# Which engine fetches the last tile of an iteration: single rows by SP and ScalarE in every iteration

### What is the reference?

```python
def _rgcn_layer(x, W, b, src, dst, edge_type, num_nodes):
    xt = jnp.einsum('ni,rio->rno', x, W)
    msg = jax.nn.relu(xt[edge_type, src] + b)
    return jax.ops.segment_sum(msg, dst, num_segments=num_nodes)

x = x + gnn(layernorm(x))        # two such layers, W0, b0 and W1, b1
# ffn: fx = x W_fx + b_fx; weights = softmax((x W_x + b_x) W_slice / temp) per head;
# slice tokens = weights^T fx / norm; attention among the 64 tokens of a head;
# out = (weights attention) W_out + b_out
x = x + ffn(layernorm(x))
```

### What does the change do?

Every iteration from number 9 in layer one and from number 1 in layer two, but the last of each layer, now has its last tile fetched in single rows: rows 0 to 75 by SP, rows 76 to 127 by ScalarE. `carried` has two slots, used in turn, so the fetch for iteration i may begin when iteration i-2 has used its slot. Each (engine, layer, slot) has its own semaphore. ScalarE issues 16 rows (112 to 127) in one place of its iteration and 36 (76 to 111) in another. GpSimd gathers 31 tiles in each of these iterations. The list of row numbers has 48 entries of 128 instead of 24, and the integer iota moves into the space of `stage` to make room. Of the diff, declarations of shapes are left out, as is the same edit in GpSimd's layer one and the passing on of the new argument.

```diff
@@ -106,8 +106,9 @@
     ranks = len(BLOCKS_BY_RANK)
     early_tiles = sorted_groups * QUAD + HALVES * (ranks - QUAD)
     first_carried = staged + 1
-    carried1, carried2 = (iters - first_carried) // 2, iters // 2
-    row_batch = 32
+    pairs1, pairs2 = (iters - 1 - first_carried) // 2, (iters - 2) // 2
+    carried1, carried2 = 2 * pairs1 + 1, 2 * pairs2 + 1
+    sp_rows, row_batch = 76, 32
     assert first_carried % 2 == 1 and iters % 2 == 1
     assert HALVES * KEPT_STAGED * QUAD == blocks - 2 and sorted_groups <= full_groups
     assert tab_blocks * P * rels * P <= 1 << 24
...
@@ -165,8 +165,8 @@
         worst = sb("worst", [1, 1])
         flag = sb("flag", [1, 1], I32)
         dst_now = sb("dst_now", [P, TILES])
-        carried = sb("carried", [P, dim])
-        rows_by_tile = sb("rows_by_tile", [iters // 2, P], I32)
+        carried = sb("carried", [P, 2, dim])
+        rows_by_tile = sb("rows_by_tile", [iters - 1, P], I32)
         stage = sb("stage", [P, HALVES * FREE_STAGED * QUAD, dim])
         early_row = sb("early_row", [P, early_tiles], I32)
         given_row = sb("given_row", [P, sorted_edges], I32)
...
@@ -250,7 +251,8 @@
         s_x_again = sem("s_x_again")
         s_rows_stored = sem("s_rows_stored")
         s_rows_loaded = sem("s_rows_loaded")
-        s_carried = [[sem(f"s_carried{layer}_{half}") for half in range(2)] for layer in range(2)]
+        s_carried_sp = [[sem(f"s_carried_sp{layer}_{slot}") for slot in range(2)] for layer in range(2)]
+        s_carried_act = [[sem(f"s_carried_act{layer}_{slot}") for slot in range(2)] for layer in range(2)]
         s_w0 = [sem(f"s_w0_{c}") for c in range(banks)]
         s_w1 = sem("s_w1")
         s_wslot = [sem(f"s_wslot{s}") for s in range(out_slots)]
...
@@ -358,6 +360,19 @@
             view = table[0:tab_blocks * P * rels, :].rearrange("(k p r) o -> k p (r o)", p=P, r=rels)
             return view[k] if isinstance(k, int) else view[bass.ds(k, 1)].rearrange("a p n -> (a p) n")
 
+        def carry_rows(queue, engine, layer, tile, slot, first, last, semaphore):
+
+            table = (table1, table2)[layer]
+            for batch in range(first, last, row_batch):
+                end = min(batch + row_batch, last)
+                listed = bass.at_runtime_partition(rows_by_tile[0:1, batch:end], tile)
+                _, rows = nc.values_load_multi_w_load_instructions(
+                    listed, engines=[engine], min_val=0, max_val=tab_blocks * P * rels,
+                    skip_runtime_bounds_check_because="eight times a node and a relation, as the other gathers take them")
+                for p, table_row in enumerate(rows, batch):
+                    queue.dma_start(carried[p:p + 1, slot, :], table[bass.ds(table_row, 1), :]
+                                    ).then_inc(semaphore[layer][slot], 16)
+
         block = ctx.enter_context(nc.Block())
 
 
...
@@ -401,16 +416,10 @@
                     weights_dram[bass.ds(k, 1)].rearrange("a p n -> (a p) n")
                 sp.dma_start(view, weights).then_inc(s_w_stored, 16)
 
-            def carry_rows(layer, tile, first, last):
-
-                table = (table1, table2)[layer]
-                for batch in range(first, last, row_batch):
-                    listed = bass.at_runtime_partition(rows_by_tile[0:1, batch:batch + row_batch], tile)
-                    _, rows = nc.values_load_multi_w_load_instructions(
-                        listed, engines=[mybir.EngineType.SP], min_val=0, max_val=tab_blocks * P * rels,
-                        skip_runtime_bounds_check_because="eight times a node and a relation, as the other gathers take them")
-                    for p, table_row in enumerate(rows, batch):
-                        sp.dma_start(carried[p:p + 1, :], table[bass.ds(table_row, 1), :]).then_inc(s_carried[layer][p // (P // 2)], 16)
+            def fetch(layer, tile, slot, first=0, last=sp_rows):
+                if first == 0:
+                    sp.wait_ge(s_used[quads - 1], tile + layer * iters)
+                carry_rows(sp, mybir.EngineType.SP, layer, tile, slot, first, last, s_carried_sp)
 
             def free_weights(k):
                 sp.wait_ge(s_w_stored, (k + 1) * 16)
...
@@ -478,59 +487,59 @@
             sp.dma_start(w_x_sb, w_x.rearrange("(k p) n -> p k n", p=P)).then_inc(s_small, 16)
             load_w(w1, [s_w1] * banks)
             sp.wait_ge(s_sorted, 1)
-            odd_last = edge_row[:, 0:(iters - 1) * slots].rearrange("p (m s) -> p m s", s=2 * slots)[:, :, 2 * slots - 1]
+            last_columns = edge_row[:, 0:(iters - 1) * slots].rearrange("p (m s) -> p m s", s=slots)[:, :, slots - 1]
             with nc.allow_non_contiguous_dma("a column of 4-byte rows, once"):
-                sp.dma_start(carried_rows.rearrange("m p -> p m"), odd_last).then_inc(s_rows_stored, 16)
+                sp.dma_start(carried_rows.rearrange("m p -> p m"), last_columns).then_inc(s_rows_stored, 16)
             sp.wait_ge(s_rows_stored, 16)
             sp.dma_start(rows_by_tile[:, :], carried_rows).then_inc(s_rows_loaded, 16)
             sp.wait_ge(s_rows_loaded, 16)
             sp.wait_ge(s_flag, 1)
             general = sp.value_load(flag[0:1, 0:1], min_val=0, max_val=1)
             with sp.If(general == 0):
-
-                def carry_half(layer, tile, half, uses=None):
-                    if uses is not None:
-                        sp.wait_ge(s_used[quads - 1], uses)
-                    carry_rows(layer, tile, half * P // 2, (half + 1) * P // 2)
-
-                def carry_tile1(m, load=None):
-                    for half in range(2):
-                        first_use = isinstance(m, int) and m == 0
-                        carry_half(0, m + first_carried // 2, half,
-                                   None if half or first_use else m * 2 + first_carried)
-                        if load and half:
-                            load()
-                        n = m * 2 + (first_carried - 2 + half)
+                kept = x[P - OFFSET:P - OFFSET + (blocks - 2) * P, :].rearrange("(k b p) d -> k p b d", b=4, p=P)
+
+                def load_kept(i):
+                    for h in range(HALVES):
+                        sp.wait_ge(s_used[h * half_quads], staged + 2)
+                    sp.dma_start(res_slots[:, bass.ds(i * (4 * dim), 4 * dim)].rearrange("p (b d) -> p b d", b=4),
+                                 kept[bass.ds(i, 1)].rearrange("a p b d -> (a p) b d")).then_inc(s_x_again, 16)
+
+                def carry_pair1(m, loads):
+                    for ahead in range(1, 3):
+                        fetch(0, m * 2 + (first_carried + ahead), ahead % 2)
+                        if loads and ahead == 2:
+                            load_kept(m)
+                        n = m * 2 + (first_carried - 2 + ahead)
                         store_table(n + tab_blocks, n, 0, table2)
 
                 with sp.Fori(0, first_carried - 2) as n:
                     store_table(n + tab_blocks, n, 0, table2)
-                carry_tile1(0)
-                for h in range(HALVES):
-                    sp.wait_ge(s_used[h * half_quads], staged + 2)
-                kept = x[P - OFFSET:P - OFFSET + (blocks - 2) * P, :].rearrange("(k b p) d -> k p b d", b=4, p=P)
-                with sp.Fori(1, 13) as m:
-                    carry_tile1(m, lambda: sp.dma_start(
-                        res_slots[:, bass.ds((m - 1) * (4 * dim), 4 * dim)].rearrange("p (b d) -> p b d", b=4),
-                        kept[bass.ds(m - 1, 1)].rearrange("a p b d -> (a p) b d")).then_inc(s_x_again, 16))
-                with sp.Fori(13, carried1) as m:
-                    carry_tile1(m)
-                store_table(2 * tab_blocks - 2, tab_blocks - 2, 0, table2)
+                fetch(0, first_carried, 0)
+                store_table(first_carried - 2 + tab_blocks, first_carried - 2, 0, table2)
+                with sp.Fori(0, 12) as m:
+                    carry_pair1(m, True)
+                with sp.Fori(12, pairs1) as m:
+                    carry_pair1(m, False)
+                for n in range(tab_blocks - 3, tab_blocks - 1):
+                    store_table(n + tab_blocks, n, 0, table2)
                 store_table_halves(2 * tab_blocks - 1, tab_blocks - 1, 0, table2)
                 sp.wait_ge(s_stored[0], 16 * stores_all)
-                for half in range(2):
-                    carry_half(1, 0, half, None if half else iters + 1)
-                store_weights(0)
-                with sp.Fori(1, carried2) as m:
-                    for half in range(2):
-                        if half == 0:
-                            sp.wait_ge(s_used[quads - 1], m * 2 + (iters + 1))
-                        carry_rows(1, m, half * P // 2, half * P // 2 + row_batch)
-                        free_weights(m * 2 + (half - 2))
-                        carry_rows(1, m, half * P // 2 + row_batch, (half + 1) * P // 2)
-                        store_weights(m * 2 + (half - 1))
```

(128 more changed lines are left out.)

### What did one profiled run look like?

One profiled execution on the slowest core, in us unless ns is written; L12 is line 12 of the kernel. 1 busy time (PEld: TensorE's weight loads), 2 busy tenths in 40 slices (PEclk: granted clock), 3 DMA queues, 4 the chain that ended last, 5 costly groups with the idle time before them and its releaser, 6 DMA issues.

```text
span 4306.7 us, 50378 instructions
## 1 busy us (share of the span) xinstructions
PE 3045.1 (71%) x9533; PEld 2025.7 (47%) x9533; DVE 1327.5 (31%) x2475; ACT 520.0 (12%) x941; POOL 2948.6 (68%) x3115
## 2 busy tenths in 40 slices
PE   8998876766667676677766666666666666666669
PEld 3344654444444444444444444444444444444447
DVE  6664332222221222222223323333232323333232
ACT  3342100000000000000000111111111110111110
POOL 2036777777777777777777777777777777777740
PEclk9999998888887888888887878897788887888889
DMA  8357444444444444444443333333333333333336
GB/s 224 127 193 211 131 144 137 146 132 141 146 141 131 146 141 134 134 136 136 127 143 111 114 112 113 114 113 113 114 114 112 114 114 111 114 114 114 112 90 172
DMA packets 255940, 568.86 MB, mean 132 GB/s; under 512 B 101653, under 2 KB 130965, under 8 KB 243414
## 3 DMA queue, kind: packets, MB, share of 16 engines
q0 software_dynamic: 147936, 404.16, 32.8%
q1 hardware_dynamic: 100722, 156.25, 10.7%
q10 hardware_dynamic: 7044, 6.40, 0.4%
HBM read 444.27 MB, written 122.30 MB: 132 GB/s over the span
## 4 chain that ended last, share of the span: by engine, by line
POOL 43%; PE 24%; issue 18%; DMA 6%; SPq 5%; DVE 4%; POOLq 0%; DVEq 0%; ACT 0%; ACTq 0%
POOL messages L613 43%; PE ps_q L1333 11%; PE ps_sum L1421 9%; DMA messages<-table,rows_now 6%; SPq L413 3%; PE ps_q L1618 2%; SPq L409 1%; PE ps_q L1466 1%; DVE rows_now L1037 1%; DVE h_block L1112 0%; DVE h_block L1118 0%; DVE carry L1120 0%; DMA messages<-table,edge_row 0%; PE ps_tr L1319 0%; DMA carried<-table 0%
## 5 line engine op out<-in xcount | busy, mean ns | idle before, releaser
L613 POOL DMA_INDIRECT messages<-table,rows_now x2954 | 2802.4, 949 | 909.0 <-issue 869.5
L1421 PE MATMUL ps_sum<-messages,onehot 128*128 128x256 f32 x6036 | 1922.0, 476 | 1143.4 <-DMA messages<-table,rows_now 1082.4
L1421 PEld LDWEIGHTS ps_sum<-messages,onehot 128*128 128x128 f32 x6036 | 1368.0, 236 | 1665.3 <-DMA messages<-table,rows_now 1170.3
L1333 PE MATMUL ps_q<-w_rel,x_t 128*128 128x512 f32 x1568 | 701.1, 600 | 0.6 <-ACT x_t L725 0.6
L1333 PEld LDWEIGHTS ps_q<-w_rel,x_t 128*128 128x128 f32 x1568 | 301.6, 195 | 340.9 <-issue 335.0
L916 DVE TENSOR_TENSOR table_out<-ps_q,bias 128x512 f32<-128x512 f32 x392 | 266.3, 690 | 626.8 <-PE ps_q L1333 623.0
L1038 DVE TENSOR_TENSOR onehot<-ps_tr,edge_col 128x2048 f32<-128x2048 f32 x196 | 449.1, 2291 | 0.0
L1112 DVE TENSOR_TENSOR h_block<-ps_sum,carry 128x256 f32<-128x256 f32 x98 | 41.6, 425 | 1315.3 <-PE ps_sum L1421 1315.3
L740 ACT ACTIVATE table_out<-table_out 128x512 f32<-128x512 f32 x392 | 246.3, 628 | 653.5 <-DVE table_out L916 653.5
L1118 DVE TENSOR_TENSOR h_block<-h_block,ps_sum 64x256 f32<-64x256 f32 x98 | 41.6, 424 | 752.3 <-PE ps_sum L1421 752.3
L725 ACT ACTIVATE x_t<-ps_x 128x192 f32<-128x192 f32 x97 | 27.0, 278 | 1233.6 <-PE ps_x L1319 1233.6
(11 more groups left out here) (186 smaller groups left out, 1226.3 us busy)
## 6 DMA issues: line engine op xcount, KB each, us to landing
table<-table_out SPq DMA_DIRECT2D x96, 1024.0 KB, 4.4
carried<-table SPq DMA_DIRECT2D x5632, 1.0 KB
messages<-table,rows_now POOLq DMA_INDIRECT x2954, 2.8
w_rel<-slice_weights_t SPq DMA_DIRECT2D x50, 256.0 KB, 3.7
slice_weights_t<-weights_t SPq DMA_DIRECT2D x49, 256.0 KB, 2.3
res<-in_x SPq DMA_DIRECT2D x12, 512.0 KB, 4.0
out<-table_out ACTq DMA_DIRECT2D x48, 128.0 KB, 3.3
res<-in_x SPq DMA_DIRECT2D x3, 1536.0 KB, 9.7
```

Source lines behind the costliest of these rows:

```text
L613: pool.indirect_dma_start(out=target, out_offset=None, in_=table, in_offset=bass.IndirectOffsetOnAxis(ap=rows, axis=0)).then_inc(semaphore ...
L1333: last = mm(ps_q[c][:, :], x_t[:, slot, k * P:(k + 1) * P], w_rel[:, k, c * bank:(c + 1) * bank], start=(k == 0), stop=(k == 1))
L1421: last = mm(ps_sum[h][:, 0:dim], onehot[:, h, t, :], source, start=(t == 0), stop=(t == tiles[-1]))
```

### How fast was the old version?

| | |
|---|---|
| time, median of 3 runs | 4308.47 us (4306.7 to 4312.96) |
| profiled execution | 4308.48 us, span 4306.7 us |
| GpSimd (POOL) busy | 2948.6 us, 68% of the span |
| TensorE (PE) busy | 3045.1 us, 71% |
| VectorE (DVE) busy | 1327.5 us, 31% |
| ScalarE (ACT) busy | 520.0 us, 12% |
| gathers of GpSimd in the iterations after the first | 2954, 949 ns each |
| single-row transfers into `carried`, by SP | 5632 |
| software queue (GpSimd), share of the 16 DMA engines | 32.8% |
| hardware queue of SP / of ScalarE | 10.7% / 0.4% |
| granted TensorE clock, mean | 0.854 of full speed |

### What happened to the run time?

New time over old: 1.0193, so slower.

| | before | after |
|---|---|---|
| time, median of 6 runs each | 4306.13 us (4302.92 to 4312.96) | 4390.92 us (4386.23 to 4393.47) |
| ratio after / before, 95% interval | | 1.0193 (1.018 to 1.0206) |
| profiled span | 4306.7 us | 4390.1 us |
| gathers of GpSimd, mean | 2954, 949 ns | 2912, 952 ns |
| single rows by SP / by ScalarE | 5632 / 0 | 6536 / 4472 |

The 42 gathers are gone, as meant, and the kernel is 85 us longer.

A forecast was written before the change was run, and what follows sets the result against it. GpSimd's gathers were taken to set the pace: 42 fewer at 1.25 us take 52.5 us off 4308.5 us, giving 4256 us; a few us of SP's excess make it 4260 us, range 4251 to 4292 us.

The forecast's parts named there:

- What bounds the kernel, and what a gather is worth: In the changed iterations GpSimd's gathers set the pace, one every 1.25 us; 42 fewer save 52.5 us.
- A row at 0.41 us, on either engine: Issuing a single row takes SP 0.41 us; ScalarE's rows were priced the same.
- The strongest way to a slower kernel: Two issuing queues slow each other, or rows cost ScalarE more: 0.5 us a row, about 4700 us; any slowdown over 0.2%: 0.11.
- SP's time per iteration, 38.5 to 40.1 us: SP's 76 rows (31.3 us), three loads and a store nearly fill the 38.75 us of 31 gathers.
- the sum's 6.8 to 8.4: Three loads of row numbers on SP in each iteration, about 2.8 us a load, the short one by its size.
- The lead of one iteration, 38 us in each layer: SP may fetch one iteration ahead, absorbing some 38 us of lag per layer; only excess over about 0.8 us an iteration shows.
- ScalarE's gaps, with one copy up to 3 us later: In layer two 16 rows (8 to 9 us) and 36 (17 to 20 us) fill gaps; slack absorbs the weights copy's delay.

### Why was the prediction wrong?

**The outcome.** The kernel took 4390.9 us; 4260 us (4251 to 4292) was forecast. The main cause is that SP's program of one iteration (76 single-row transfers, the loads of their row numbers, a store, and every second time the jump back of its loop) is longer than GpSimd's: in layer one 43.8 us and then 41.8 us, against the 38.75 us that 31 gathers take. With 12 of SP's 76 rows left out, and nothing else changed, the kernel took 4258.5 us. With ScalarE's 52 rows left out instead it took 4393.2 us.

**What bounds the kernel, and what a gather is worth: right.** The prediction gave 1.25 us to each of 42 gathers, 52.5 us in all and 4256 us. Where SP has room, this is what comes: 4258.5 us with 12 of SP's rows left out.

**A row at 0.41 us, on either engine: right.** 76 rows with two loads inside took 35.1 us on SP, 36 rows 14.9 us on ScalarE. The strongest way to a slower kernel was named as two queues slowing each other, at 0.5 us a row and about 4700 us. That mechanism did not appear: SP's 76 rows took 35.1 us with ScalarE's queue silent too. The Trainium skill, page "DMA: Bandwidth & Descriptors", section "Issuing engines are not separate DMA queues", says that starting DMAs from several engines saves only the time the sequencers need to start them. The trace agrees in this: a row of 1 KB took SP 0.41 us to issue, whether or not ScalarE issued beside it.

**SP's time per iteration, 38.5 to 40.1 us: the step that failed.** It summed rows, three loads of row numbers and a store, priced from rows of layer two alone, and left out the jump back of SP's loop, which comes once in two iterations. The chain of the kernel after has the jump as 5.84 + 2.64 = 8.5 us of unexplained issue in the first loop of layer one, 4.9 us in the second and 3.4 us in layer two. Per iteration that is 4.2, 2.4 and 1.7 us. The first added to the sum gives 42.7 to 44.3 us, where 87.6 / 2 = 43.8 us were measured; the second gives 40.9 to 42.5, with 41.8 us in the pace ((43.2 + 40.4) / 2); the third 40.2 to 41.8, with 80.2 / 2 = 40.1 us (from 3027.24 to 3107.42). With the loops unrolled to twice the length, so with half the jumps, the kernel took 4340.6 us, 50 us less.

The other terms came out at the upper end of the sum in layer one. Three loads, the first of them behind a store, took 4.17 + 2.10 + 0.94 = 7.2 us, in the sum's 6.8 to 8.4 (its lower end, 2.8 + 2.8 and a short load by its size, is 6.7 rather than 6.8), and an iteration without a jump took 40.2 us (1029.82 to 1070.00); in layer two such an iteration took 38.5 us (3027.24 to 3065.76).

So the jump is not the whole excess. Where it was unrolled away, the load that then stood directly behind the store took 5.4 instead of 2.1 us, and a load of x (0.7 us from issue to issue) lies in every second iteration too. In the kernel with half the jumps, two iterations in a row without one took 82.5 us (1018.85 to 1101.34), still over the 77.5 us that GpSimd needs for them. By these rows, an estimate, layer one would stay bound by SP with no jump at all. What brought the kernel below the one before was fewer rows on SP.

A part of the jump could have been read before. SP's timeline of the kernel before has, in layer one and in layer two:

```profile
1050.70 0.39 SPq L388 DMA_DIRECT2D table<-table_out  x1
1055.50 28.97 SPq L413 DMA_DIRECT2D carried<-table  x64
...
1091.77 0.38 SPq L388 DMA_DIRECT2D table<-table_out  x1
1099.56 28.79 SPq L413 DMA_DIRECT2D carried<-table  x64
...
3106.64 0.39 SPq L402 DMA_DIRECT2D slice_weights_t<-weights_t  x1
...
3144.81 0.39 SPq L402 DMA_DIRECT2D slice_weights_t<-weights_t  x1
```

From a store to the next row it is 7.8 us with the jump between and 4.8 without in layer one, 5.7 and 3.3 us in layer two (the next rows start at 3112.31 and 3148.10). Only the stretches of issued rows were added up, not the time from one store to the next. The 3.0 us more in layer one would have told only a part: in the first loop of the kernel after the same two gaps are 11.3 and 5.2 us (1106.20 to 1117.45, 1064.80 to 1070.00), 6.1 us more.

**The lead of one iteration, 38 us in each layer: right as a mechanism, and spent; in layer two too large.** An excess of 43.8 - 38.75 = 5 us uses up 38 us in seven or eight iterations. The fetches begin at iteration 9, and the pace broke at 16. After that every iteration pays its whole excess. From 15 to 47 the kernel after fell from 3.5 to 117.3 us behind. The last iteration of the layer gave back 11 us (117.3 to 106.4). Layer two gave back some 10 more, down to 97.4 us at iteration 96, and its last iteration 12, which leaves the 85 us. In layer two SP's 40.1 us are 1.4 us over 38.75. Its lead there was 23 us and not 38, since its fetch for iteration 50 began 16 us after the slot was free (2354.17 after 2337.88) and 39 us is where no lead is left. It lasted to about iteration 84, because the sums themselves took 39.2 us an iteration.

**ScalarE's gaps, with one copy up to 3 us later: right for the rows, wrong late in layer two.** The 16 and the 36 rows lay where they were put. The copy of the weights began 2.5 to 6.4 us after the end of the sums up to iteration 72, against 2.2 to 2.9 us in the kernel before. Later it began up to 14.7 us after, against 3.4. ScalarE's rows aren't the reason: with all of them left out the copy came up to 15.1 us after the end of the sums. The trace names SP, which lets ScalarE write the tile only after 32 rows of its own fetch (24.84 us of idle time ahead of the copy at 3761.43). The prediction did not have this tie between the two queue engines. Whether the late copies cost time of their own is not shown. With 64 rows on each engine in layer one alone the kernel took 4282.0 us, 0.55% faster than before, so ScalarE had room for 12 rows more there.

**A symptom that isn't the cause.** VectorE waited 866.9 us for table stores, and GpSimd's idle time followed VectorE's list of rows. Both hang on the store that stands behind 76 rows. With 12 rows fewer ahead of it, in the same order, VectorE waited for TensorE as before.

### What carries over to other kernels?

A queue engine that issues single rows is a worker with a full program: take its period from one landmark of the trace to the same landmark one turn of its loop later, with register loads and the jump back in it, and compare that with the pace of the engine to be relieved. Prefetching ahead hides an excess only until the lead is spent: the excess of an iteration, times the iterations, less one lead, is what appears at the end. When a load is split between two issuers, leave out a few rows of one, then of the other: it tells in two runs whose program is the longer.

### What did the runs show that was not expected?

A jump back over a long loop body on SP shows 2.7 to 3.5 us of issue in layer two of the kernel after, 4.8 to 5.2 us in the second loop of layer one, and 8.3 to 9.4 us in two pieces in the first (5.84 + 2.64 us at 1636). With ScalarE's rows left out the first loop has the same 8.3 to 9.4 us. The Trainium skill, page "Advanced Engine Details and Errata", section "Control Flow Timing", has branch-always at about 51 ns and compare-and-branch at about 108 ns; the measurement decides, and from the branch to the next instruction it is far above both. The page "Runtime: NRT & Kernel Launch" of the Trainium skill, section "Instruction fetch mechanics", says that a taken branch to a target outside the engine's two-page window forces a fetch of the page by DMA before execution goes on. The trace fits that, since the stretch vanished where the jump was unrolled away, but the fetch as its cause is not shown.

Two things narrow it down. Doubling the loop body doesn't raise the price: with a turn twice as long the first loop's jumps show 8.3 to 9.0 us. With 64 rows of SP in an iteration instead of 76 the second piece is gone, and 4.0 to 5.4 us are left, much as in the kernel before (4.8 to 5.5 us). And the DMA queue that the profile calls instruction carried 447 packets in the kernel after and 226 before; 415 with half of SP's jumps, but only 240 without ScalarE's rows, where SP's jumps cost the same. So most of the added instruction traffic is ScalarE's, and it doesn't lengthen SP's jump. Why the first loop pays two pieces is open.

The first load of row numbers took 4.2 us right after the 1 MB table store in layer one (4.17 at 1682.30; 5.37 at 1095.80 with the loops unrolled) and 2.5 us after the 256 KB store in layer two (2.52 at 3063.08). After a jump it took 2.1 us in both layers.
